# A fused layer of two Fourier feed-forwards and linear attention: the second score block of a pair goes to other PSUM banks and directly behind the first

## The chip, the cores and the metric

The kernel runs on the 8 cores of one Trainium2 chip, each core working on one batch element of its own, with no traffic between cores. The time is the device time in microseconds (us) of the slowest core, median of the runs; lower is better.

## The reference, cut to what matters

The input is `x` of 8 x 4096 x 1024 in float32; each core has one 4096 x 1024 slice. One layer is computed in three steps:

```python
x = x + 0.5 * ffn(layernorm(x))          # ffn: fft, product with a sparse complex matrix, ifft, + bias
q = (layernorm(x) @ Wq), 16 heads of 64
x = x + tril(q @ k) @ v                  # k = v = layernorm(x) by heads, no softmax
x = x + 0.5 * ffn(layernorm(x))
```

The feed-forward is linear, so at its start the kernel folds transform, matrix and inverse transform into one real 1024 x 1024 matrix. The attention has no softmax, so it is computed as a running state: for each group of 128 rows, the part inside the group (`tril(q k) v`, "scores" and "value") plus the rows' queries times the summed `k v` of all groups before ("inter" and "state").

## The kernel before, in words

**Tiling.** The 4096 rows are 32 groups of 128, taken in 16 pairs. After a prologue that folds the weights (to about 113 us), a loop over the pairs `P` runs. In pair `P` the groups are `a1, b1` (attention now), `a2, b2` (first feed-forward, of the next pair) and `a, b` (last feed-forward, of the previous pair). The last pair has its own written-out order.

**Split operands.** Every operand of TensorE is kept as two float16 planes, a coarse one that ScalarE makes (`qU`, `qX`, `sX`, `vU`, `pU`) and a rest that VectorE makes behind it from the same source (`qV`, `qY`, `sY`, `vV`, `pV`). Every product is thus two matmuls.

**Order.** The order of work is written out by hand, once for each engine: `@block.tensor`, `@block.scalar`, `@block.vector`, `@block.gpsimd`, `@block.sync`. Engines meet only by semaphores (`wait_ge`, `then_inc`), and each engine works off its list strictly in that order. Thus every `wait_ge` holds up all that is listed behind it on its engine.

**Around the change.** In a pair, TensorE computes eight query blocks `pe_query` (lines 465 and 471, 16 matmuls each, the full 128 x 128 array). Blocks 0 to 3 go to the two banks of `ps_A[qbank(P, 0)]`, blocks 4 to 7 to those of `ps_A[qbank(P, 1)]`. `qbank(P, 0)` is 0, and 1 in the last pair. After each two blocks ScalarE reads them out to `qX` (`sc_query`, line 775, counts `m_px`) and VectorE to `qY` (`ve_query`, line 1010, counts `m_py`).

Scores come in four blocks per pair: group `a1` and `b1`, each with halves `w` = 0 (heads 0 to 7) and `w` = 1. `pe_score` (line 487) has 16 matmuls of 64 contraction rows; each pair of them occupies the upper and the lower 64 rows of the array (`tile_position`). All four blocks go to `ps_T`, two banks that the transposes use too. VectorE multiplies a block by the triangular mask into `sM` (`ve_mask`, line 1023, counts `m_ma`), ScalarE makes `sX` of it (`sc_score`, line 784, counts `m_ax`), VectorE `sY` (`ve_score`, line 1032, counts `m_ay`). `pe_value` (line 540) uses `sX`, `sY`; `pe_state` (line 503) and `pe_inter` (line 525, again 64 contraction rows in two halves) are the running state. `pe_ffn` (lines 410 and 423 in the trace) is the feed-forward of other groups, which the list spreads between these as filling. The feed-forward of `a2` (in the last pair of `b`) goes to the same `ps_A[qbank(P, 0)]` as soon as the queries are read out.

TensorE's list from the fifth query block on is, before: query 4, score `a1` half 0, query 5 and 6, wait until the first mask has read `ps_T`, score `b1` half 0, query 7, two parts of feed-forward, state `a1`, wait for the second mask, score `a1` half 1, inter `a1`, feed-forward, value, and so on.

Of the kernel before, what the change touches and what calls it, by code (L numbers as in the profile page):

```python
# [43 lines left out]
def build_program():  # L44
# [15 lines left out]
    with contextlib.ExitStack() as S0:  # L60
        E0 = S0.enter_context
        with contextlib.ExitStack() as S2:
            ps_all = S2.enter_context(nc.psum_tensor("ps_all", [128, 4096], F32))
        ps_T = E0(nc.psum_tensor("ps_T", [128, 1024], F32))
        ps_A = [E0(nc.psum_tensor("ps_A0", [128, 1024], F32)),
                E0(nc.psum_tensor("ps_A1", [128, 1024], F32))]
# [161 lines left out]
        def qbank(P, half):  # L228
            return 1 - half if P == NP - 1 else half

        def oddbank(g):

            return qbank(g // 2, 1)

        def bank(i):
            return ps_all[:, 512 * i:512 * (i + 1)]
# [224 lines left out]
        def pe_query(pe, P, blocks):  # L461
            for ob in blocks:
                slot = ps_A[qbank(P, ob // 4)][:, 256 * (ob % 4):256 * (ob % 4 + 1)]
                for kb in range(8):
                    pe.matmul(slot, tile128(wQX, kb, ob), qU[:, 256 * kb:256 * (kb + 1)],  # L465
                              start=(kb == 0), stop=False)
                if P == 0 and ob == 0:
                    pe.wait_ge(m_pv[2], 2)
                    pe.wait_ge(m_qy, 8)
                for kb in range(8):  # L470
                    last = pe.matmul(slot, tile128(wQY, kb, ob), qV[:, 256 * kb:256 * (kb + 1)],  # L471
                                     start=False, stop=(kb == 7))
                if ob % 2:
                    last.then_inc(m_q, 1)

        def pe_score(pe, g, w):
            P, j = g // 2, g % 2
            dst = ps_T
            pe.wait_ge(m_px, 4 * P + 2 * w + 2)
            pe.wait_ge(m_py, 4 * P + 2 * w + 2)  # L480
            for p in range(4 * w, 4 * w + 4):
                t0 = 256 * p + 128 * j
                for n, (kk, qq) in enumerate(((qU, qX), (qV, qY))):
                    for half in range(2):
                        c0 = 512 * half + 128 * (p % 4)
                        rows = slice(64 * half, 64 * half + 64)
                        last = pe.matmul(dst[:, c0:c0 + 128], kk[rows, t0:t0 + 128],  # L487
                                         qq[rows, t0:t0 + 128],
                                         start=(p % 4 == 0 and n == 0), stop=(p % 4 == 3 and n == 1),
                                         tile_position=(64 * half, 0), skip_group_check=True)  # L490
            last.then_inc(m_s, 1)
# [56 lines left out]
        def _(pe):  # L548
# [76 lines left out]
            for P in range(NP - 1):  # L625
                a, b, a1, b1, a2, b2 = [2 * P - 2 + i for i in range(6)]
                if P:
                    pe.wait_ge(m_e[1], a1 + 1)
                    pe_ffn(pe, 3, a, 0, range(4))
                    pe_t_read(pe, 2, a1)  # L630
                    pe_transpose(pe, 3, b, nA[1])
                    pe_ffn(pe, 3, a, 0, range(4, 8))
                    pe_t_read(pe, 3, b)
                else:
                    pe_t_read(pe, 2, a1)
                pe_transpose(pe, 2, b1, n2[1])
                if P:
                    pe.wait_ge(m_e[1], b1 + 1)
                    pe_ffn(pe, 3, b, 1, range(4))
                if P:  # L640
                    pe_t_read(pe, 2, b1)
                    pe_transpose(pe, 1, a2, nA[0])
                    pe_ffn(pe, 3, b, 1, range(4, 8))
                    pe.wait_ge(m_e[3], a + 1)
                else:
                    pe.wait_ge(m_pu[2], 2)
                    pe.wait_ge(m_qx, 8)
                    pe.wait_ge(m_e[1], 1)
                pe_query(pe, P, (0, 1))
                if P:  # L650
                    pe_t_read(pe, 1, a2)
                    pe_transpose(pe, 1, b2, nA[1])
                else:
                    pe_transpose(pe, 1, a2, nA[0])
                pe_query(pe, P, (2, 3))
                if P:
                    pe.wait_ge(m_e[3], b + 1)
                else:
                    pe_t_read(pe, 1, a2)
                    pe_transpose(pe, 1, b2, nA[1])  # L660
                    pe.wait_ge(m_e[1], b1 + 1)
                pe_query(pe, P, (4,))
                pe_t_read(pe, 1, b2)
                pe_score(pe, a1, 0)
                pe_query(pe, P, (5, 6))
                pe.wait_ge(m_ma, 4 * P + 1)
                pe_score(pe, b1, 0)
                pe_query(pe, P, (7,))
                pe_ffn(pe, 1, a2, 0, range(2))
                pe_state(pe, a1)  # L670
                pe.wait_ge(m_ma, 4 * P + 2)
                pe_score(pe, a1, 1)
                pe_inter(pe, a1)
                pe_ffn(pe, 1, a2, 0, range(2, 4))
                pe_value(pe, a1, 0)
                pe.wait_ge(m_ma, 4 * P + 3)
                pe_score(pe, b1, 1)
                pe_ffn(pe, 1, a2, 0, range(4, 6))
                pe_value(pe, a1, 1)
                pe_ffn(pe, 1, a2, 0, range(6, 8))  # L680
                pe_state(pe, b1)
                pe_inter(pe, b1)
                pe_value(pe, b1, 0)
                pe.wait_ge(m_px, 4 * P + 4)
                pe.wait_ge(m_py, 4 * P + 4)
                pe_ffn_half(pe, b2, 1, 0, 0)
                pe_value(pe, b1, 1)
                pe.wait_ge(m_ma, 4 * P + 4)
                pe_transpose(pe, 3, a1, nA[0])
                pe_ffn_half(pe, b2, 1, 0, 1)  # L690
                pe.wait_ge(m_e[2], 2 * b1 + 1)
                pe_ffn_half(pe, b2, 1, 1, 0)
                pe_t_read(pe, 3, a1)
                pe_transpose(pe, 2, a2, n2[0])
                pe_ffn_half(pe, b2, 1, 1, 1)
# [14 lines left out]
            pe.wait_ge(m_e[3], a + 1)  # L710
            pe_query(pe, P, (4,))
            pe_score(pe, a1, 0)
            pe_query(pe, P, (5, 6))
            pe.wait_ge(m_ma, 4 * P + 1)
            pe_score(pe, b1, 0)
            pe_query(pe, P, (7,))
            pe_ffn(pe, 3, b, 1, range(2))
            pe_state(pe, a1)
            pe.wait_ge(m_ma, 4 * P + 2)
            pe_score(pe, a1, 1)  # L720
            pe_inter(pe, a1)
            pe_ffn(pe, 3, b, 1, range(2, 4))
# [130 lines left out]
        def _(se):  # L853
# [59 lines left out]
            for P in range(NP):  # L913
                a, b, a1, b1, a2, b2 = [2 * P - 2 + i for i in range(6)]
                more = P < NP - 1
                if P:
                    sc_round(se, 2, a1)
                    sc_var(se, 2, b1)
                else:
                    sc_var(se, 2, b1)  # L920
                    sc_round(se, 2, a1)
                if P:
                    sc_round(se, 3, b)
                sc_round(se, 2, b1)
                if more:
                    sc_round(se, 1, a2)
                sc_query(se, P, 0)
                if more:
                    sc_round(se, 1, b2)
                sc_query(se, P, 1)  # L930
                sc_score(se, a1, 0)
                sc_query(se, P, 2)
                sc_query(se, P, 3)
                sc_score(se, b1, 0)
                sc_state(se, a1)
                sc_score(se, a1, 1)
                sc_score(se, b1, 1)
                sc_var(se, 3, a1)
                if more:
                    sc_state(se, b1)  # L940
                    sc_var(se, 2, a2)
                sc_round(se, 3, a1)
                sc_var(se, 3, b1)
# [70 lines left out]
                                    op1=ALU.subtract).then_inc(m_py, 1)  # L1014

        def ve_mask(ve, g, w):
            src = ps_T
            n = 4 * (g // 2) + 2 * w + g % 2
            ve.wait_ge(m_s, n + 1)
            if n >= 2:  # L1020
                ve.wait_ge(m_ax, n - 1)
                ve.wait_ge(m_ay, n - 1)
            ve.tensor_tensor(sM[n % 2][:, :].rearrange("p (h q) -> p h q", q=128),  # L1023
                             src[:, :].rearrange("p (h q) -> p h q", q=128),
                             smask[:, :].unsqueeze(1).broadcast_to([128, 8, 128]),
                             op=ALU.mult).then_inc(m_ma, 1)
# [85 lines left out]
        def _(ve):  # L1112
# [64 lines left out]
            for P in range(NP):  # L1177
# [48 lines left out]
                    ve_rest(ve, 1, b2)  # L1226
                ve_query(ve, P, 1)
                ve_mask(ve, a1, 0)
                ve_query(ve, P, 2)
                ve_score(ve, a1, 0)  # L1230
                ve_mask(ve, b1, 0)
                ve_query(ve, P, 3)
                ve_score(ve, b1, 0)
                ve_mask(ve, a1, 1)
# [96 lines left out]
```

## Time and profile before

| | us |
|---|---|
| median of 3 runs | 978.02 (977.96 to 1143.75) |
| the profiled execution: its time | 977.56 |
| its span on the slowest core (core 5), first to last instruction | 975.7 |
| spans of the eight cores | 972.0 to 975.7 |
| TensorE (PE) busy | 931.8 (95%) |
| VectorE (DVE) busy | 685.0 (70%) |
| ScalarE (ACT) busy | 405.3 (42%) |
| GpSimd (POOL) busy | 234.1 (24%) |
| mean granted TensorE clock | 0.991 to 0.994 of full |

All rows further down are of core 5. Its time of 977.56 lies 1.9 above its span, and 0.5 below the median of the runs. Busy time of PE counts matmuls whose ends are modelled and which overlap one another; so short stops between them are read from starts, or from the chain of work, and not from the busy share.

### The profile page before, as it was taken

What the parts mean: (1) busy time and instruction counts of PE and PEld (TensorE: products, weight loads), DVE (VectorE), ACT (ScalarE), POOL (GpSimd) and SP (SyncE); (2) the same over time, 40 slices, a digit from 0 to 9 for tenths busy, and PEclk for the clock granted to TensorE, in tenths of its full rate; (3) what the DMA queues carried; (4) which work ended last, traced back from release to release, by engine and by line L of the source; (5) the groups of instructions that cost most, each with busy time, mean ns of one, the idle gap of its engine ahead of it and who ended that gap; (6) DMA issues with size and microseconds to landing.
All of it is one profiled execution on the core that took longest, in us unless ns stands there. A gap on an engine that the chain in (4) does not pass through costs nothing.

```text
span 975.7 us, 24041 instructions; the slowest of 8 cores (972.0 to 975.7 us)
## 1 busy us (share of the span) xinstructions
PE 931.8 (95%) x9156; PEld 628.3 (64%) x9156; DVE 685.0 (70%) x851; ACT 405.3 (42%) x589; POOL 234.1 (24%) x275
## 2 busy tenths in 40 slices
PE   2899699999999999999999999999999999999997
PEld 2686465757676675757575766757575766657573
DVE  5889877575767767585767677685757577776653
ACT  3866534252524344352525343342525243433431
POOL 0022123132231304132321314031322313040302
PEclk9999799999999999999999999999999999999999
DMA  9652201102020201101020201011020202000001
GB/s 272 229 173 87 86 2 42 47 2 88 2 88 3 82 7 44 45 23 67 2 87 2 87 1 66 24 44 45 17 72 1 88 3 87 2 36 10 22 3 65
DMA packets 15024, 52.53 MB, mean 54 GB/s; under 512 B 1601, under 2 KB 1857, under 8 KB 14913
## 3 DMA queue, kind: packets, MB, share of 16 engines
q1 hardware_dynamic: 14914, 51.00, 15.6%
q8 instruction: 76, 1.25, 0.5%
q14 instruction: 34, 0.28, 0.1%
HBM read 34.22 MB, written 16.78 MB: 52 GB/s over the span
## 4 chain that ended last, share of the span: by engine, by line
PE 87%; DVE 4%; ACT 3%; issue 2%; DMA 2%; SPq 1%; POOL 0%; DVEq 0%; ACTq 0%; POOLq 0%
PE ps_A L410 32%; PE ps_A L465 11%; PE ps_A L471 11%; PE ps_A L423 10%; PE ps_T L390 8%; PE ps_T L487 4%; PE ps_S L503 2%; DMA tst<-tab 2%; PE ps_B L540 2%; PE ps_A L540 1%; PE ps_all L563 1%; PE ps_all L565 1%; PE ps_B L525 1%; PE ps_A L525 1%; PE ps_A L438 1%
## 5 line engine op out<-in xcount | busy, mean ns | idle before, releaser
L410 PE MATMUL ps_A<-wMX,pU 128*128 128x512 f16 x736 | 170.8, 382 | 1.3 <-ACT pU L766 1.3
L410 PE MATMUL ps_A<-wMY,pV 128*128 128x512 f16 x736 | 169.3, 379 | 0.0
L347 POOL TENSOR_TENSOR R<-R,sbias 128x1024 f32<-128x1024 f32 x64 | 150.1, 2356 | 62.4 <-DVE n L966 26.7
L465 PE MATMUL ps_A<-qU,wQX 128*128 128x256 f16 x1024 | 133.9, 274 | 2.9 <-ACT qU L755 1.8
L471 PE MATMUL ps_A<-qV,wQY 128*128 128x256 f16 x1024 | 133.5, 274 | 0.0
L339 POOL TENSOR_SCALAR rstd<-mv 128x1 f32<-128x1 f32 x64 | 12.3, 192 | 497.0 <-ACT sqj L810 495.7
L1010 DVE SCALAR_TENSOR_TENSOR qY<-ps_A,qX 128x512 f16<-128x512 f32 x64 | 44.2, 691 | 111.6 <-ACT qX L775 111.6
L410 PEld LDWEIGHTS ps_A<-wMX,pU 128*128 128x128 f16 x736 | 71.1, 98 | 79.9 <-issue 3.7
L410 PEld LDWEIGHTS ps_A<-wMY,pV 128*128 128x128 f16 x736 | 69.6, 98 | 74.0
L784 ACT ACTIVATE sX<-sM 128x1024 f16<-128x1024 f32 x64 | 67.5, 1055 | 116.4 <-DVE sM L1023 116.4
L465 PEld LDWEIGHTS ps_A<-qU,wQX 128*128 128x128 f16 x1024 | 97.7, 98 | 21.1 <-issue 3.7
L775 ACT ACTIVATE qX<-ps_A 128x512 f16<-128x512 f32 x64 | 37.9, 593 | 172.9 <-PE ps_A L471 172.9
L471 PEld LDWEIGHTS ps_A<-qV,wQY 128*128 128x128 f16 x1024 | 100.6, 98 | 12.1
L766 ACT ACTIVATE pU<-ps_T 128x1024 f16<-128x1024 f32 x64 | 65.6, 1024 | 84.1 <-PE ps_T L390 84.1
L982 DVE SCALAR_TENSOR_TENSOR pV<-pU,ps_T 128x1024 f16<-128x1024 f16 x64 | 77.9, 1217 | 19.5 <-ACT pU L766 19.4
L1023 DVE TENSOR_TENSOR sM<-ps_T,smask 128x1024 f32<-128x1024 f32 x64 | 78.1, 1220 | 18.1 <-PE ps_T L487 16.1
L1032 DVE SCALAR_TENSOR_TENSOR sY<-sX,sM 128x1024 f16<-128x1024 f16 x64 | 78.2, 1221 | 15.7 <-ACT sX L784 15.7
L810 ACT ACTIVATE sqj<-R,mv 128x1024 f32<-128x1024 f32 x64 | 73.6, 1149 | 6.2 <-ACT sqj L807 0.4
L390 PE MATMUL ps_T<-sid,nA 128*128 128x128 f32 x512 | 66.9, 274 | 2.8 <-DVE nA L966 1.9
L755 ACT ACTIVATE qU<-ps_T 128x1024 f16<-128x1024 f32 x32 | 32.8, 1024 | 81.0 <-PE ps_T L390 77.8
L390 PEld LDWEIGHTS ps_T<-sid,nA 128*128 128x128 f32 x512 | 58.1, 141 | 9.8 <-issue 3.4
L966 DVE TENSOR_SCALAR nA<-R,mv,rstd 128x1024 f32<-128x1024 f32 x32 | 26.0, 813 | 51.2 <-POOL rstd L342 51.2
(118 smaller groups left out, 1624.7 us busy)
## 6 DMA issues: line engine op xcount, KB each, us to landing
R<-x SPq DMA_DIRECT2D x32, 512.0 KB, 4.2
out<-R SPq DMA_DIRECT2D x31, 512.0 KB, 2.7
wqA<-wq SPq DMA_DIRECT2D x8, 512.0 KB, 5.0
wst<-wra SPq DMA_DIRECT2D x4, 512.0 KB, 9.6
wst<-wrb SPq DMA_DIRECT2D x4, 512.0 KB, 11.9
wst<-wia SPq DMA_DIRECT2D x4, 512.0 KB, 11.8
wst<-wib SPq DMA_DIRECT2D x4, 512.0 KB, 13.8
tst<-tab SPq DMA_DIRECT2D x4, 512.0 KB, 15.3
```

The lines of the kernel that those rows point to most:

```text
L347: gp.tensor_tensor(r[:, :], r[:, :], sbias[:, :], op=ALU.add).then_inc(m_b[k], 1)
L390: last = pe.matmul(ps_T[:, 128 * i:128 * (i + 1)], src[:, 128 * i:128 * (i + 1)], sid[:, :], is_transpose=True, start=(i % 4 == 0), stop=( ...
L410: last = pe.matmul(ps_A[a][:, 512 * h:512 * (h + 1)], plane[:, 128 * kb:128 * (kb + 1)], w[:, 1024 * kb + 512 * h:1024 * kb + 512 * (h + 1 ...
L423: last = pe.matmul(ps_A[a][:, 512 * h:512 * (h + 1)], x[:, 128 * kb:128 * (kb + 1)], w[:, 1024 * kb + 512 * h:1024 * kb + 512 * (h + 1)], ...
L465: pe.matmul(slot, tile128(wQX, kb, ob), qU[:, 256 * kb:256 * (kb + 1)], start=(kb == 0), stop=False)
L471: last = pe.matmul(slot, tile128(wQY, kb, ob), qV[:, 256 * kb:256 * (kb + 1)], start=False, stop=(kb == 7))
L766: se.activation(pU[i % 3][:, :], ps_T[:, :], AF.Copy, scale=1.0 / SPH).then_inc(m_pu[k], 1)
L784: se.activation(sX[g % 2][:, 1024 * w:1024 * (w + 1)], sM[n % 2][:, :], AF.Copy, scale=VA / VS).then_inc(m_ax, 1)
L810: se.activation(sqj[:, :], R[g % NSLOT][:, :], AF.Square, bias=m[:, 2:3], accum_out=m[:, 3:4]).then_inc(m_mv[k], 1)
L982: ve.scalar_tensor_tensor(pV[i][:, :], pU[i][:, :], 1.0 - SPH, ps_T[:, :], op0=ALU.mult, op1=ALU.add).then_inc(m_pv[k], 1)
L1023: ve.tensor_tensor(sM[n % 2][:, :].rearrange("p (h q) -> p h q", q=128), src[:, :].rearrange("p (h q) -> p h q", q=128), smask[:, :].unsqu ...
L1032: ve.scalar_tensor_tensor(sY[g % 2][:, 1024 * w:1024 * (w + 1)], sX[g % 2][:, 1024 * w:1024 * (w + 1)], -VS * VA, sM[n % 2][:, :], op0=ALU ...
```

## The change

The second score block of a pair (`b1`, half 0) no longer goes to `ps_T` but to `ps_A[qbank(P, 0)]`, whose query blocks 0 to 3 have been read out by then. The other three blocks stay in `ps_T`. On TensorE it now stands directly behind the first block, and the wait for the first mask ahead of it is dropped. Query blocks 5, 6 and 7 follow both, and one wait for both masks stands ahead of the feed-forward that writes `ps_A[qbank(P, 0)]`. On VectorE the second mask stands directly behind the first, ahead of `ve_query(2)`. On ScalarE the score step of `b1` stands ahead of `sc_query(3)` instead of behind it. All this is done in the loop and in the written-out last pair. The arithmetic and the number of matmuls are the same.

```diff
+        def score_psum(g, w):
+            return ps_A[qbank(g // 2, 0)] if w == 0 and g % 2 else ps_T
...
         def pe_score(pe, g, w):
             P, j = g // 2, g % 2
-            dst = ps_T
+            dst = score_psum(g, w)
             pe.wait_ge(m_px, 4 * P + 2 * w + 2)
             pe.wait_ge(m_py, 4 * P + 2 * w + 2)
...
                 pe_query(pe, P, (4,))
                 pe_t_read(pe, 1, b2)
                 pe_score(pe, a1, 0)
-                pe_query(pe, P, (5, 6))
-                pe.wait_ge(m_ma, 4 * P + 1)
                 pe_score(pe, b1, 0)
-                pe_query(pe, P, (7,))
+                pe_query(pe, P, (5, 6, 7))
+                pe.wait_ge(m_ma, 4 * P + 2)
                 pe_ffn(pe, 1, a2, 0, range(2))
                 pe_state(pe, a1)
-                pe.wait_ge(m_ma, 4 * P + 2)
                 pe_score(pe, a1, 1)
                 pe_inter(pe, a1)
...
             pe_query(pe, P, (4,))
             pe_score(pe, a1, 0)
-            pe_query(pe, P, (5, 6))
-            pe.wait_ge(m_ma, 4 * P + 1)
             pe_score(pe, b1, 0)
-            pe_query(pe, P, (7,))
+            pe_query(pe, P, (5, 6, 7))
+            pe.wait_ge(m_ma, 4 * P + 2)
             pe_ffn(pe, 3, b, 1, range(2))
             pe_state(pe, a1)
-            pe.wait_ge(m_ma, 4 * P + 2)
             pe_score(pe, a1, 1)
...
                 sc_score(se, a1, 0)
                 sc_query(se, P, 2)
+                sc_score(se, b1, 0)
                 sc_query(se, P, 3)
-                sc_score(se, b1, 0)
                 sc_state(se, a1)
...
         def ve_mask(ve, g, w):
-            src = ps_T
+            src = score_psum(g, w)
...
                 ve_mask(ve, a1, 0)
+                ve_mask(ve, b1, 0)
                 ve_query(ve, P, 2)
                 ve_score(ve, a1, 0)
-                ve_mask(ve, b1, 0)
                 ve_query(ve, P, 3)
                 ve_score(ve, b1, 0)
```

## Rows read from the trace of the kernel before

**Rows 1.** Busy time by engine, whole span: us, share, instructions

```profile
PE 931.8 (95%) x9156; PEld 628.3 (64%) x9156; DVE 685.0 (70%) x851; ACT 405.3 (42%) x589; POOL 234.1 (24%) x275
```

**Rows 2.** Busy time by engine in the stretch of the pairs; PEclk is the granted clock

```profile
172.00:932.00 760.00, 756.65 (x7876) 508.57 (x7874) 526.69 (x665) 299.16 (x449) 196.35 (x220) 1.00 0.11 38
```

**Rows 3.** The score line: its matmuls, and PE's one wait ahead of it

```profile
L487 PE MATMUL ps_T<-qX,qU x512: 212/216/227, 128.0 to 945.3; 64*128 64x128 f16 x171
...
PE ps_T L487 <- DVE qY L1010: 1.5, 1, 1.5
```

**Rows 4.** Chain of work, eighth pair: start us, duration us, what

```profile
505.36 0.87 PE ps_A L471 x8
506.23 0.57 PE ps_T L487 x16
506.80 0.98 PE ps_A L465 x8
507.78 0.87 PE ps_A L471 x8
...
510.40 0.55 PE ps_T L487 x16
510.95 0.98 PE ps_A L465 x8
511.93 0.87 PE ps_A L471 x8
512.80 1.73 PE ps_A L410 x8
...
515.15 0.55 PE ps_T L487 x16
515.71 0.12 PE ps_B L525
515.83 0.02 PE ps_A L525
...
516.28 1.83 PE ps_A L410 x8
```

**Rows 5.** Chain of work, last pair: the same two blocks

```profile
932.67 0.57 PE ps_T L487 x16
933.23 0.98 PE ps_A L465 x8
...
936.83 0.55 PE ps_T L487 x16
937.39 0.98 PE ps_A L465 x8
```

**Rows 6.** PE by time: pace of a score block, and value block to value block

```profile
506.51 0.23 PE L487 MATMUL ps_T<-qX,qU 64*128 64x128 f16 x2
506.56 0.23 PE L487 MATMUL ps_T<-qY,qV 64*128 64x128 f16 x2
...
950.92 0.19 PE L540 MATMUL ps_A<-vV,sY 128*128 128x64 f16 x1
950.95 0.19 PE L540 MATMUL ps_B<-vU,sX 128*128 128x64 f16 x1
```

**Rows 7.** DVE by time, eighth pair: start us, duration us

```profile
505.34 0.69 DVE L1010 SCALAR_TENSOR_TENSOR qY<-ps_A,qX 128x512 f16<-128x512 f32 x1 [1.84 <-ACT qX L775]
507.04 1.22 DVE L1023 TENSOR_TENSOR sM<-ps_T,smask 128x1024 f32<-128x1024 f32 x1 [1.01 <-PE ps_T L487]
510.06 0.69 DVE L1010 SCALAR_TENSOR_TENSOR qY<-ps_A,qX 128x512 f16<-128x512 f32 x1 [1.79 <-ACT qX L775]
...
511.80 1.22 DVE L1023 TENSOR_TENSOR sM<-ps_T,smask 128x1024 f32<-128x1024 f32 x1
513.66 0.69 DVE L1010 SCALAR_TENSOR_TENSOR qY<-ps_A,qX 128x512 f16<-128x512 f32 x1 [0.64 <-ACT qX L775]
```

**Rows 8.** ACT by time, eighth pair

```profile
509.38 0.58 ACT L775 ACTIVATE qX<-ps_A 128x512 f16<-128x512 f32 x1
512.96 0.60 ACT L775 ACTIVATE qX<-ps_A 128x512 f16<-128x512 f32 x1 [3.00 <-PE ps_A L471]
513.45 1.05 ACT L784 ACTIVATE sX<-sM 128x1024 f16<-128x1024 f32 x1
```

## The prediction

> **What bounds the kernel now.** I read the busy times first. TensorE is busy for 95% of the span, VectorE for 70%, ScalarE for 42% [rows 1]. In the stretch of the pairs, 172 to 932 us, it is busier still: 756.65 of 760.00 us, at the full granted clock [rows 2]. So in the 16 pairs TensorE's own list is the bound, and a change pays only if it takes something out of that list, or costs only if it puts a wait into it. Next I read the waits. Ahead of the score line TensorE waited once, 1.5 us in the first pair, for `qY` [rows 3]; the wait for the first mask, which the change drops, held it up in no pair. So no listed wait is there to be removed.
>
> What is left are short stops which no wait explains, and the chain of work shows them best, because its pieces lie end to end. A piece of 8 query matmuls takes 0.87 us. Directly behind a score block it takes 0.98 us [rows 4]. So 0.11 us are lost when TensorE goes from a score block (matmuls of 64 rows, two side by side) to query matmuls (the full array). A score block itself takes 0.55 to 0.57 us in the chain, but its matmuls come in twos at a spacing of 0.05 to 0.06 us (506.51, 506.56) [rows 6]: in the chain's finer count 16 x 0.0275 = 0.44 us, and 0.11 is again lost at its head. The last pair shows the same four pieces with the same durations [rows 5], and starts taken over all 16 pairs give 0.55 or 0.56 us from the first matmul of each of the 32 blocks of half 0 to the next query matmul, which is 0.44 plus the loss at its tail.
>
> **The change part by part.** *What goes.* Before, a pair goes from queries to scores and back twice: query 4, score, query 5, and query 6, score, query 7 [rows 4]. After, it does so once. One step in and one step out are gone: 2 x 0.11 = 0.22 us per pair, 16 pairs, 16 x 0.22 = 3.5 us. The matmuls are the same in number and shape, so nothing else leaves TensorE's busy time.
>
> *What comes: the boundary between two score blocks.* The kernel before has none, so its cost is bounded by the nearest rows. At the low end stands value behind value in the last pair: 950.92 and 950.95, a spacing of 0.03 us like those inside a block, although a new block with its own two waits begins there [rows 6]. That is 0. I see no reason for a gain below it, since the pace inside a block is already that of the matmuls. At the high end stands inter behind score: both are of 64 rows in two halves, and yet the first inter matmul takes 0.12 us where the next takes 0.02 [rows 4]. That is 0.11 (0.12 less 0.01 or 0.02), and would leave 16 x 0.11 = 1.8 us of gain. I take 0: as at value to value, both sides are the same line with the same form and the same two waits, already met, while inter has another line, another moving width and five waits. Both ends stay in the range.
>
> The trace thus shows a loss of 0.11 us at score to query and also at score to inter, where the array's division stays as it is [rows 4]. The Trainium skill, page "TensorEngine Tiling (Array Packing)", section "Tiling Modes", says that changing the tiling mode, and not just the tile, drains TensorE. The first of these losses agrees with it, the second does not follow from it. By the rule alone the new boundary would be free and the gain 3.5 us; by the row of inter it would be 1.8 us. The measured rows set both ends above.
>
> *The wait that is moved.* TensorE now waits for both masks ahead of the feed-forward, with all the rest of its list queued behind. The first mask starts at 507.04, and takes 1.22 us [rows 7]. The first block keeps its place, so this stays. The second score block is done about 0.45 us behind the first, long before the first mask ends, so the second mask follows at about 508.3 and ends at 509.5. The feed-forward starts at 512.80 in the chain [rows 4], 512.58 after the change. The wait is met 3.1 us ahead of time and costs nothing. Its cover are the three query blocks, 3 x 1.75 = 5.2 us; without them it would cost some 2.2 us per pair.
>
> *VectorE's list.* The second mask now stands ahead of the `qY` of query blocks 4 and 5. That one starts at 510.06, behind a `qX` that starts at 509.38 [rows 7, 8]. The query block it needs, 5, ends 0.45 us later than before; I put its `qX` at the same 509.4, because the `sX` of `a1` kept ScalarE until then anyway, or at most 0.2 later. The mask ends at 509.5, ahead of both. Cost nothing; if the mask were later, `qY` would be too, and nobody but score `a1` half 1 (515.15) asks for it.
>
> *ScalarE's list.* The `sX` of `b1` now stands ahead of the last `qX`. It can run from about 510.0 to 511.1, in the 3.00 us in which ScalarE stands idle today ahead of the `qX` at 512.96 [rows 8]. So that `qX` is not held up, and the last `qY` (513.66 to 514.35) still ends about 0.7 us ahead of score `a1` half 1, less the 0.22 by which everything moves together. It matters that this chain (query 7, `qX`, `qY`, score) starts at TensorE's own query 7: both of its ends move by the same 0.22. The hidden cover here is that 0.7 us.
>
> *The first `qY` wait.* The `qY` at 505.34 ends at 506.03, and the first score block's own start is then 0.14 us later. That is close: the first entry may be set by this wait rather than by the step from one form to another. But the first entry stays in any case; the entry that is removed is the second, where no wait is near (its `qY` has long been there).
>
> *Other queues.* No DMA, no GpSimd instruction and none of SyncE's moves. The end of the kernel, where TensorE waits for norms, hangs on the value blocks of the last pair, so it comes earlier by the same 0.22.
>
> **The sum.** The profiled execution took 977.56; less 3.5 it would be 974.0. It lies 0.5 below the median of the runs, 978.02. Against the median the forecast is 978.0 - 3.5 = 974.5.
>
> **The rivals.** *Half the gain.* The boundary between two score blocks costs 0.11 as that to inter does, for instance because the output goes to other banks. For it: the row at 515.71 [rows 4], where the banks change too. Against it: value to value. It gives 978.0 - 1.8 = 976.3.
>
> *No gain.* The stops belong to the score block itself, or to its two waits, and not to the crossing; two blocks in a row then lose 0.22 between them, and the change reorders without doing what it could. For it: state to score, too, has a piece of 0.55 [rows 4]. Against it: the loss behind a score block lies in front of queries, which have no waits. It gives 978.0.
>
> *Slower: the second mask arrives too late and gates the feed-forward.* Place: the new wait ahead of the feed-forward. It decides from the point where the second mask ends later than about 512.4. If the mask ran where it runs today, 511.80 to 513.02 [rows 7], it would be met at 513.16 (0.14 for the semaphore, as above) against 512.58: 0.58 x 16 = 9.3 us lost, less the gain of 3.5: 978.0 + 5.8 = 983.8. For it: VectorE is the second engine in load, and now has three operations in a row there. Against it: it is idle for 1.01 and 1.79 us around the first mask [rows 7], so the second one has a hole to go to.
>
> **How the numbers follow.** Full gain 0.62, half the gain 0.25, none 0.08, slower 0.05. The predicted time is that of the first, 974.5. The range takes in full and half gain with the 0.5 us by which executions differ, and reaches some way to no gain: 973.4 to 977.3. A measurement of this kernel tells about 2% (19.6 us) from no change. No case here reaches it: faster by over 2% 0.01, within 2% 0.97, slower by over 2% 0.02, the last for a gate that I priced too low.
>
> **What would show it.** Right: in the chain one piece of 32 score matmuls of about 1.0 us per pair, behind it one query piece of 0.98 us and then only pieces of 0.87; pair to pair 0.2 us shorter; the two masks 1.1 to 1.2 us apart. Half: a score piece near 1.1 us. Slower: a wait of the feed-forward line for `sM`. The prediction is wrong above all if TensorE loses something new elsewhere in the pair, such as at score `a1` half 1, whose cover is only 0.7 us.

## The result and the profile after

The changed kernel takes 974.85 us (median of 7 runs, 973.92 to 975.09) where the kernel before takes 978.02. The ratio is 0.9963, with a 95% interval of 0.9953 to 0.9973. That is a small gain, 3.2 us between the medians, clear of noise and well under 2%. The forecast was 974.5, range 973.4 to 977.3.

(In some executions four or all eight cores of a chip show a lower granted clock than usual, whatever the kernel; the ratios and the times of e3, e4 and e7 leave those out, and for e5 and the first runs of e1, e7 and e8, which have no other, I give spans and waits of cores 0 to 3 instead of a time.)

The chain of work of the changed kernel, eighth pair, answers to [rows 4] (start us, duration us, what):

```profile
502.78 0.87 PE ps_A L474 x8
503.66 0.57 PE ps_T L490 x16
504.22 0.45 PE ps_A L490 x16
504.67 0.98 PE ps_A L468 x8
505.65 0.87 PE ps_A L474 x8
506.52 0.87 PE ps_A L468 x8
507.40 0.87 PE ps_A L474 x8
508.27 0.87 PE ps_A L468 x8
509.14 0.87 PE ps_A L474 x8
510.02 1.73 PE ps_A L413 x8
```

The first score block keeps its 0.57. The second, now into `ps_A`, takes 0.45, which is nothing but its 16 matmuls. One query piece of 0.98 follows, and all others are of 0.87. The last pair shows the same three pieces. Over the 15 places like this in the stretch 172 to 930 us, the two blocks take 1.00 or 1.01 us from their first matmul to the next query; before, each alone took 0.55 or 0.56, with a step in and a step out of its own.

VectorE and ScalarE in the same pair, which answer to [rows 7] and [rows 8]:

```profile
504.47 1.23 DVE L1022 TENSOR_TENSOR sM<-ps_T,smask 128x1024 f32<-128x1024 f32 x1 [1.01 <-PE ps_T L490]
505.61 1.22 DVE L1022 TENSOR_TENSOR sM<-ps_A,smask 128x1024 f32<-128x1024 f32 x1
507.49 0.69 DVE L1009 SCALAR_TENSOR_TENSOR qY<-ps_A,qX 128x512 f16<-128x512 f32 x1 [0.66 <-ACT qX L774]
...
510.87 0.69 DVE L1009 SCALAR_TENSOR_TENSOR qY<-ps_A,qX 128x512 f16<-128x512 f32 x1 [1.56 <-ACT qX L774]
```

```profile
507.28 1.05 ACT L783 ACTIVATE sX<-sM 128x1024 f16<-128x1024 f32 x1
510.17 0.60 ACT L774 ACTIVATE qX<-ps_A 128x512 f16<-128x512 f32 x1 [1.84 <-PE ps_A L474]
```

The second mask follows 1.14 us behind the first and ends at 506.83, 3.2 us before the feed-forward (510.02 in the chain) asks for it. ScalarE stands idle for 1.84 us ahead of the last `qX`, so the moved `sX` cost nothing. The last `qY` ends at 511.56, 0.8 us ahead of score `a1` half 1 (512.37 in the chain), which is the cover it had before. In the stretch 172 to 915 us no wait of TensorE is on record, before or after.

**Where the time went.** The profiled span fell from 975.7 to 972.9, 2.8 us. The first score block of the first pair starts 0.78 us earlier (127.25 against 128.03), which is the prologue and not the change. From there to the first score block of the last pair it is 801.40 us instead of 804.58: 3.18 less over 15 pairs, 0.21 per pair. The rest of the kernel takes 1.16 us more on this core, and there the granted clock (third number from the end) is lower in the six us around TensorE's last waits. Before and after:

```profile
953.00:959.00 6.00, 4.20 (x16) 2.05 (x17) 4.60 (x8) 2.45 (x5) 3.10 (x3) 0.76 0.22 86
```

```profile
950.00:956.00 6.00, 4.68 (x15) 1.73 (x14) 3.75 (x5) 2.45 (x5) 3.17 (x4) 0.57 0.21 87
```

This last stretch differs between the cores of one execution whatever the kernel. From the first score block of the last pair to the end, the eight cores take 41.5 to 43.1 us before, 42.8 to 44.2 in the changed kernel, and 41.5 to 44.4 in e2 below, which takes the time of the kernel before; the longer ones are those with less clock behind the waits (in e2 the clock withheld adds up to 0.3 us on core 4, which takes 41.5, and to 3.4 on core 0, which takes 44.4). The distance from the first pair to the last, on the other hand, is 804.3 to 804.6 us on all eight cores before and 801.2 to 801.6 on all eight after.

### The profile page after: what moved, and what is told of

Its sections match the earlier page's. It is cut to its first block, busy times and chain, and to the rows that moved or that the text cites. A ratio compares the mean times of both kernels' runs of the same rounds, so it can differ in the third digit from the quotient of the medians.

```text
span 972.9 us, 24025 instructions; the slowest of 8 cores (970.7 to 972.9 us)
## 1 busy us (share of the span) xinstructions
PE 930.3 (96%) x9156; PEld 630.5 (65%) x9156; DVE 684.0 (70%) x851; ACT 405.4 (42%) x589; POOL 234.1 (24%) x275
## 4 chain that ended last, share of the span: by engine, by line
PE 89%; DVE 4%; ACT 2%; issue 2%; DMA 1%; POOL 0%; SPq 0%; DVEq 0%; ACTq 0%; POOLq 0%
PE ps_A L413 32%; PE ps_A L468 12%; PE ps_A L474 12%; PE ps_A L426 10%; PE ps_T L393 9%; PE ps_T L490 3%; PE ps_S L506 2%; PE ps_B L543 2%; PE ps_A L543 1%; PE ps_all L566 1%; PE ps_all L568 1%; PE ps_B L528 1%; PE ps_A L528 1%; DMA wst<-wib 1%; PE ps_A L490 1%
## 5 line engine op out<-in xcount | busy, mean ns | idle before, releaser
L1022 DVE TENSOR_TENSOR sM<-ps_T,smask 128x1024 f32<-128x1024 f32 x48 | 58.7, 1223 | 23.8 <-PE ps_T L490 23.8
```

## The experiments

To compare kernels by their pairs alone, I use one number of each trace besides the ratio: the mean distance between the first score blocks of the second and the fifteenth pair, divided by 13 (before: (884.60 - 181.45) / 13). It is that of the slowest core (core 0 for e5); in the kernels with a ratio and a pair time the eight cores of one execution agree on it within 0.04 us.

| kernel | pair, us | ratio to before (95%) |
|---|---|---|
| before | 54.09 | 1 |
| changed | 53.87 | 0.9963 (0.9953 to 0.9973) |
| e2, query between the blocks | 54.07 | 0.9999 (0.9990 to 1.0008) |
| e3, two more crossings | 54.34 | 1.0035 (1.0023 to 1.0048) |
| e6, second merge | 53.54 | 0.9915 (0.9901 to 0.9929) |
| e7b, fewer waits | 53.65 | 0.9935 (0.9916 to 0.9955) |
| e8b, second merge and fewer waits | 53.44 | 0.9897 (0.9881 to 0.9914) |
| e9, four more met waits | 54.18 | 1.0018 (1.0008 to 1.0028) |
| e5, late mask | 54.71 | no ratio |
| e4, inter's waits early | not compared | 1.0146 (1.0130 to 1.0163) |
| e1b, one bank | not compared | 1.0483 (1.0462 to 1.0503) |

**e2: put one query block between the two score blocks, leave all else changed.**

```diff
                 pe_score(pe, a1, 0)
+                pe_query(pe, P, (5,))
                 pe_score(pe, b1, 0)
-                pe_query(pe, P, (5, 6, 7))
+                pe_query(pe, P, (6, 7))
```

> The changed kernel with one query block (5) put between the two score blocks; the banks, the masks' order and the single wait stay as changed. Theory (the gain is one round trip of TensorE between score matmuls and query matmuls, 0.11 us on each side, 16 pairs): the gain of the change is gone, 974.9 + 3.3 = 978.2 us, ratio to the kernel before 1.000. Rival (the gain comes from the other banks, the dropped wait or VectorE's order): 974.9, ratio 0.9965.

Measured 978.29 against 978.36 beside it: the whole gain is gone. The chain shows the round trip again:

```profile
506.14 0.56 PE ps_T L490 x16
506.70 0.98 PE ps_A L468 x8
507.68 0.88 PE ps_A L474 x8
508.56 0.55 PE ps_A L490 x16
509.11 0.98 PE ps_A L468 x8
```

The banks, the dropped wait and the order of VectorE and ScalarE stayed as changed, so none of them is the gain. They only make it possible.

**e3: three stretches of score matmuls instead of one** (8, 16 and 8, a query block between each). On ScalarE the last `sc_query` stands ahead of the second `sc_score` again, as in the kernel before.

```diff
+                pe_score(pe, a1, 0, (0, 2))
+                pe_query(pe, P, (5,))
+                pe_score(pe, a1, 0, (2, 4))
+                pe_score(pe, b1, 0, (0, 2))
+                pe_query(pe, P, (6,))
+                pe_score(pe, b1, 0, (2, 4))
+                pe_query(pe, P, (7,))
...
+                sc_query(se, P, 3)
                 sc_score(se, b1, 0)
-                sc_query(se, P, 3)
```

> The changed kernel with the 32 score matmuls of the pair of blocks cut in three stretches (8, 16, 8) with a query block between each; ScalarE's last query step ahead of its second score step as in the kernel before. Theory: two round trips more than in the changed kernel, one more than before: 974.9 + 2 x 0.21 x 16 = 981.6 us, ratio to before 1.0035. Rival (loss goes with score blocks or their waits, not with crossings): no more than 974.9 to 978.

Measured 981.85, ratio 1.0035. Two round trips more than the changed kernel cost 54.34 - 53.87 = 0.47 us per pair, one (e2) 0.20. The cost goes with the number of crossings.

```profile
507.04 0.34 PE ps_T L490 x8
507.38 0.98 PE ps_A L468 x8
508.36 0.87 PE ps_A L474 x8
509.23 0.33 PE ps_T L490 x8
509.56 0.22 PE ps_A L490 x8
509.79 0.98 PE ps_A L468 x8
```

Eight matmuls take 0.33 behind a query and 0.22 behind score matmuls, although there the output moves from `ps_T` to `ps_A`, and although `pe_score` has its two waits there too. So neither the bank nor these two waits are the loss at the head.

Nor does every change of shape cost it. In the changed kernel the value block, 64 columns on the full array, comes once behind feed-forward, 512 columns on the full array, and once behind inter, which uses the array in two halves of 64 rows:

```profile
515.33 0.06 PE ps_B L543 x2
...
521.69 0.16 PE ps_B L543 x2
```

The first costs nothing, the second 0.10 us. What costs the 0.10 us is the change of the array's division.

**e1: the second block in `ps_T` still, directly behind the first, with the wait for the first mask.** What the banks buy.

```diff
         def score_psum(g, w):
-            return ps_A[qbank(g // 2, 0)] if w == 0 and g % 2 else ps_T
+            return ps_T
...
                 pe_score(pe, a1, 0)
+                pe.wait_ge(m_ma, 4 * P + 1)
                 pe_score(pe, b1, 0)
```

> The changed kernel without the other banks: the second score block goes to ps_T again and, still directly behind the first, waits until the first mask has read it. What the banks buy. Theory: TensorE stands from the end of the first block, 0.44 us after its start, to the end of the first mask, 0.85 + 1.22 us after it, plus 0.14 for the semaphore, some 1.75 us in each of 16 pairs: 974.9 + 28 = 1003 us. Rival (the engines have room to hide it): 974.9.

The first run gave no time to compare, but on cores 0 to 3 it gave spans of 1022.2 to 1023.0, and on core 0 the wait: 29.2 us in 16 times, 1.83 each. I ran it again:

> The same kernel as e1_one_bank, again. There TensorE waited 1.83 us for the first mask in each pair, and in most pairs the granted clock fell to its lower level for some 3 us behind that wait: 971.3 + 16 x 1.83 + 12 x 1.7 = about 1021 us of span. If the lower clock was that chip's disturbance, 1003 instead.

Measured 1027.81, ratio 1.0483. The wait is the same (first row, of the waits), and behind it the chain shows query pieces of double length:

```profile
PE ps_T L490 <- DVE sM L1024: 29.2, 16, 1.9
...
530.78 0.62 PE ps_T L490 x16
531.40 1.82 PE ps_A L468 x8
533.22 1.69 PE ps_A L474 x8
534.91 0.87 PE ps_A L468 x8
```

The granted clock ahead of the wait, behind it, and later (third number from the end: 1.00, 0.52 and 1.00):

```profile
520.00:528.00 8.00, 8.00 (x75) 7.25 (x74) 2.60 (x4) 2.22 (x3) 3.41 (x2) 1.00 0.40 131
...
531.40:534.90 3.50, 3.50 (x19) 2.49 (x19) 1.23 (x1) 0.22 (x1) 0.00 (x0) 0.52 0.02 5
534.90:540.00 5.10, 5.10 (x41) 3.66 (x38) 2.57 (x4) 2.14 (x3) 0.00 (x0) 1.00 0.00 0
```

So TensorE, at full clock and fully busy until then, waited 1.83 us and then ran for 3.5 us almost wholly at 1.2 instead of 2.4 GHz. Between the waits of neighbouring pairs lie 55.8 to 56.0 us in 4 of 14 cases, 57.4 to 57.7 in 9 and 56.9 in the first, so this happened in most pairs, at some 1.6 us each. The pairs without it are 2.0 us longer than those of the changed kernel (55.9 against 53.87). That is the wait counted by starts: 2.46 us from the first matmul of the first block to that of the second, instead of 0.45. The 1.83 on record count from the modelled end of the last matmul and so come out shorter. The order alone, without a second place for the output, would have cost 47.5 us (1027.81 against 980.28 beside it).

**e5: VectorE's order of before, the second mask behind the `qY` and the first `sY`.** The slower rival's gate.

```diff
                 ve_mask(ve, a1, 0)
-                ve_mask(ve, b1, 0)
                 ve_query(ve, P, 2)
                 ve_score(ve, a1, 0)
+                ve_mask(ve, b1, 0)
```

> The changed kernel with VectorE's order of before: the second mask behind the qY of query blocks 4 and 5 and the first sY. Prices the gate named as the slower rival in the prediction. In the changed kernel these two end at 5.65 us after the first score block's start (509.31 less 503.66); a mask behind them runs from there to about 6.8, plus 0.14 for the semaphore, and the feed-forward is due at 6.25: 0.7 us lost in each of 16 pairs, 974.9 + 11 = 986 us, with a wait ahead of the feed-forward line. If the gate does not hold TensorE, 974.9.

On cores 0 to 3 the spans are 984.4 to 986.8, where the changed kernel has 970.7 to 972.9. The feed-forward waits for the mask in every pair, as worked out (row of the waits, core 0):

```profile
PE ps_A L413 <- DVE sM L1022: 11.1, 16, 1.0
```

The gate is real, and VectorE's part of the change is what keeps it open. Counted by starts it costs more than the 0.7 us per pair on record: from the first query matmul behind the score blocks to the feed-forward it is 6.10 us instead of 5.25, so 0.85 per pair and 13.6 in 16 pairs. That accounts for the growth of the spans, about 14 us, and for the pairs (54.71 against 53.87).

**e4: the five waits of the inter block moved ahead of the state block in front of it.** This asks about the row that had set the high end, score to inter.

```diff
+        def pe_inter_ready(pe, g):   # the five waits, taken out of pe_inter
...
+                pe_inter_ready(pe, a1)
                 pe_state(pe, a1)
                 pe_score(pe, a1, 1)
                 pe_inter(pe, a1)
...
+                pe_inter_ready(pe, b1)
                 pe_state(pe, b1)
                 pe_inter(pe, b1)
```

> The changed kernel; the five waits of the inter block, all long met, are moved ahead of the state block in front of it (in the last pair ahead of the feed-forward piece). Asks what the 0.11 us between score and inter and the 0.22 to 0.27 us between state and inter are. If they are TensorE's sequencer working off waits behind short matmuls: score to inter falls to 0 and state to inter to 0.11, 0.11 x 16 + 0.15 x 15 = 4 us less, 970.9. If they are the engine draining: nothing moves, 974.9. Between: only the part of state to inter above 0.11 goes, 2.2 us, 972.6.

A miss: three runs took 992.2 to 993.6, ratio 1.0146. The chain of core 0 says why, and answers the question all the same ("issue" is time in which the engine waited for nothing that the profile shows):

```profile
518.44 1.73 PE ps_A L413 x8
520.16 0.79 issue
520.96 0.69 PE ps_S L506 x32
521.65 0.55 PE ps_T L490 x16
522.21 0.03 PE ps_B L531
522.23 0.00 PE ps_A L531
```

Inter now follows score with no loss (0.03, before 0.12). But the waits were not long met at their new place. The last `qY` ends there at 519.98, and the state block starts at 520.96. Between lie the step from one engine to the other, 0.14 elsewhere, and seven more waits that are met already, that is, whose condition holds when TensorE comes to them: (0.98 - 0.14) / 7 = 0.12 us for each. Ahead of the second state block, the read-out of the output ends at 529.44 and state starts at 530.22 with six met waits between: (0.78 - 0.14) / 6 = 0.11. Two other runs give the same price. From the end of the late mask to the next matmul it is 0.26 us in e5, where one met wait follows the late one, and 0.36 in e1b, where two do. The recorded stops ahead of state came to 21.2 us in 30 times. The expectation overlooked that behind a late wait nothing hides the met ones, so that each is paid in full. My reading is that TensorE's sequencer, the part that works off waits and issues matmuls, has then lost its lead over the matmuls.

**e7: leave out the waits that an earlier wait on the same list has met, and move none.**

```diff
         def pe_inter(pe, g):
-            pe.wait_ge(m_px, 4 * (g // 2) + 4)
-            pe.wait_ge(m_py, 4 * (g // 2) + 4)
...
             pe.wait_ge(m_e[2], 2 * g)
-            pe.wait_ge(m_su, g)
-            pe.wait_ge(m_sv, g)
+            if g == NG - 1:
+                pe.wait_ge(m_su, g)
+                pe.wait_ge(m_sv, g)
```

(and the same for `m_px`, `m_py` in the second score block of each half, and `m_vv` in `pe_value`)

> The changed kernel without waits that an earlier wait on TensorE's own list has already met: in the inter block those for qX, qY, sU, sV (only the one for the read-out of the output stays; the last group keeps sU, sV), in the second score block of each half both, in the value block the one for vV. No wait is moved to an earlier place this time. Theory (the stops at score to inter and state to inter are TensorE's sequencer working off waits behind short matmuls): score to inter falls from 0.11 to about 0, state to inter from 0.26 to about 0.11 us, 15 pairs: 3.7 us less, 971.2. Rival (what the run with the waits moved earlier gained there came from its sequencer having stood still before): 974.9.

In the first run cores 0 to 3 had spans of 967.1 to 969.3, where the changed kernel has 970.7 to 972.9. Again:

> The same kernel as e7_fewer_waits, again, for a time beside an undisturbed run of the kernel before: 971.2 us by the theory, 974.9 by its rival.

Measured 973.37 against 980.28 beside it (this chip's own level of the kernel before), ratio 0.9935. On the changed kernel's 974.85 scale, 978.0 x 0.9935 is 971.7. The chain at score to inter, and at state to inter:

```profile
513.29 0.55 PE ps_T L491 x16
513.85 0.03 PE ps_B L528
513.87 0.00 PE ps_A L528
...
521.19 0.62 PE ps_S L507 x32
521.82 0.13 PE ps_B L528
```

Score to inter costs nothing now. State to inter keeps 0.11, as it does in e4, where no wait stands between the two. There the form changes: state divides the array by columns (128 x 64), inter by rows (64 x 128). In the starts, the state block up to inter went from 0.74 us to 0.63 and the score block up to inter from 0.55 to 0.46, median of 14 each; with the waits single pairs had up to 0.83 and 0.72, without them none had. The waits left out ahead of the second score block of the first half and of value changed nothing there: the blocks in front take 0.45 and 1.74 us as before.

**e9: four more met waits between the two score blocks of the changed kernel.** The same question from the other side.

```diff
+            if w == 0 and g % 2:
+                for _ in range(2):
+                    pe.wait_ge(m_px, 4 * (g // 2) + 2)
+                    pe.wait_ge(m_py, 4 * (g // 2) + 2)
```

> The changed kernel with four more waits, long met, between the two score blocks: six ahead of the second instead of two. Asks whether met waits alone can open a stop where the form of the matmuls does not change. Theory (TensorE's sequencer needs 0.05 to 0.1 us for each, and is a few tenths of a us ahead of the matmuls there): the second block's piece grows from 0.45 to between 0.6 and 0.9 us, 978 to 982 us. Rival (met waits cost nothing): 0.45, 974.9.

Ratio 1.0018, 0.31 us per pair more than the changed kernel. The pair of blocks, 1.00 us before, takes 1.28 here:

```profile
507.44 0.57 PE ps_T L494 x16
508.00 0.09 issue
508.09 0.62 PE ps_A L494 x16
508.72 0.98 PE ps_A L468 x8
```

From the first block's first matmul to the second's it is 0.70 to 0.87 us, median 0.73, instead of 0.45. Waits alone open the stop, with no change of form and none that is late.

**e6: the same merge once more, for the second halves.** The outputs of `b1` half 1 go to the upper bank of `ps_A[0]` and the lower of `ps_A[1]`, which are neighbours, and the feed-forward is done by column halves. On VectorE both masks of the second half stand together, ahead of `ve_state` and the `sY`.

```diff
         def score_psum(g, w):
+            if w and g % 2 and g < NG - 1:
+                return ps_all[:, 1536:2560]
...
-                pe_ffn(pe, 1, a2, 0, range(2))
+                pe_ffn_half(pe, a2, 0, 0, 0)
                 pe_state(pe, a1)
                 pe_score(pe, a1, 1)
+                pe_score(pe, b1, 1)
                 pe_inter(pe, a1)
-                pe_ffn(pe, 1, a2, 0, range(2, 4))
+                pe_ffn_half(pe, a2, 0, 0, 1)
                 pe_value(pe, a1, 0)
-                pe.wait_ge(m_ma, 4 * P + 3)
-                pe_score(pe, b1, 1)
-                pe_ffn(pe, 1, a2, 0, range(4, 6))
+                pe.wait_ge(m_ma, 4 * P + 4)
+                pe_ffn_half(pe, a2, 0, 1, 0)
```

> The changed kernel and the same idea once more: score b1 half 1 goes directly behind score a1 half 1, into the upper bank of ps_A[0] and the lower of ps_A[1], which lie side by side; the feed-forward of a2 is done by column halves so that the upper bank is free until its mask has been read; both masks together on VectorE. 15 pairs, the last keeps its order. Theory: the round trip value, score, feed-forward goes, 0.21 x 15 = 3.2 us: 971.7, ratio to before 0.9935. Rival (the mask of b1 gates the feed-forward's second half, or sY of a1 comes late for its value block, because VectorE now has the second mask and the state first): a new wait shows ahead of the feed-forward or the value line, and the time is 974.9 or more.

Measured 970.3 against 978.36, ratio 0.9915. That is more than expected: 53.87 - 53.54 = 0.33 us per pair instead of 0.21. The other 0.12 is mainly the stop at score to inter:

```profile
509.22 0.63 PE ps_S L508 x32
509.85 0.55 PE ps_T L492 x16
510.40 0.45 PE ps_all L492 x16
510.85 0.03 PE ps_B L530
```

Behind 32 score matmuls inter's five waits hardly show: the second block takes 0.45 to 0.53 us up to inter, median 0.46. A likely reason, not tested alone, is that TensorE's sequencer has 0.9 us to work them off instead of 0.45. The number of matmuls is not all, though: behind the 32 of state, which has four waits of its own, the same five still take 0.11 (0.74 us here, 0.63 in e7).

**e8: both.** The kernel of e6 with the waits of e7 left out.

> The second merge (970.3) with the same waits left out. Its score to inter boundary is already near 0, so only state to inter is left, 0.15 x 15 = 2.2 us: 968.1. Rival: nothing, 970.3.

Cores 0 to 3 of the first run had spans of 963.6 to 964.7. Again:

> The same kernel as e8_merge_fewer_waits, again, for a time beside an undisturbed run of the kernel before: 968.1 us by the theory, 970.3 by its rival. The trace of e8's undisturbed die (spans 963.6 to 964.7 against 965.5 to 967.4 of the second merge alone) speaks for the first.

Ratio 0.9897 (0.9881 to 0.9914), the best of the series. Per pair it is 0.10 us faster than e6, where the step from state to inter alone would give 0.11.

## Why the prediction was right, and where it was not

- **TensorE's list is the bound, and no listed wait is there to remove:** right. No wait is on record in either kernel between 172 and 915 us.
- **What goes, 0.22 us per pair:** right. 0.21 to 0.22 is measured (54.09 to 53.87), and e2 and e3 show that it follows the number of round trips.
- **Score block to score block, taken as 0 between 0 and 0.11:** right in size (0.45 for the block, all of it its 16 matmuls), and with this the rival of half the gain falls. The reason given for the high end was wrong: the row of inter was read as a possible cost of other banks, or left open. In e3 the change of bank costs nothing, and e7, supported by e6 and e9, shows that it was inter's met waits behind short matmuls.
- **"Short stops which no wait explains":** right at the crossings, not right at inter. The view of the waits names the waits that were met late, and leaves out what met ones cost. So the prediction had no explanation for the loss at score to inter. Once the waits are gone, the steps between blocks cost 0.10 to 0.11 us at query to score, score to query and state to inter, and 0 at score to score and score to inter. By the Trainium skill, page "TensorEngine Tiling (Array Packing)", section "Tiling Modes", a change of tiling mode drains TensorE. The trace agrees with it at each of these steps.
- **The moved wait:** right. It is met 3.2 us ahead, forecast 3.1. The priced gate exists, but was priced too low: e5 made it, at 0.85 us per pair where the prediction had 0.58, and 13.6 us where it had 9.3. One met wait follows the late one there (0.26 us from the mask's end to the feed-forward, where 0.14 was taken), and the feed-forward's place in the chain lies 0.16 behind its start.
- **VectorE's and ScalarE's lists at nothing:** right. `qX` of blocks 4 and 5 starts 3.20 us behind the first score block, before 3.21.
- **The sum:** 3.5 forecast, 3.2 measured between the medians. The missing 0.3 is within what executions differ by; over the 15 distances between pairs alone it is 3.18 of 3.3.

## What to carry to other kernels

Where TensorE is the bound and no wait is left, count how often its list changes between forms of matmul, and put blocks of the same form side by side; each change cost 0.11 us here. A free place in PSUM is what makes that possible, and the reader of that place must be early: without the banks the same order cost 4.8% against the kernel before. Short blocks also expose met waits ahead of the next one, so leave out waits that an earlier wait in the same list implies, and don't gather waits behind one that may be late. To see an effect of a few tenths of a us per round, compare the distances between rounds inside the trace and not the span of one core.

## What the runs showed of the hardware that was not expected

- A met wait is not free on TensorE. Behind a late one it took 0.11 to 0.12 us each (e4; 0.36 against 0.26 in e1b and e5); four more between two short blocks took about 0.3 us (e9); inter's five took 0.10 us behind 16 score matmuls, about nothing behind 32 (e6), and 0.11 behind the state block (e7). Two behind 8 score matmuls took nothing (e3).
- After a wait of 1.83 us the granted clock fell to its lower level in most pairs, and the work behind it took about 1.6 us more, nearly as much again as the wait (e1b). The price forecast for that kernel before its first run, 1003 us, left this out and was 22 us too low (978.0 x 1.0483 = 1025); about 4 of the 22 are the wait itself, 2.0 us per pair by starts where 1.75 was taken.
- The last stretch of the kernel differs between the cores of one execution by up to 3 us (41.5 to 44.4 in e2), as much as the effect studied here, and the longer ones had less clock behind the last waits. The mean distance between pairs differed by 0.04 us at most, save in e1b, where the clock falls inside the pairs.
